# Tridiagonalisation that carries the unit column, with a signed root and PSUM-held intermediates

## Chip, cores and metric

One Trainium2 chip, 8 cores, one program on all of them; each core computes 16 of the 128 batches. The metric is the device time in microseconds of the slowest core.

## The reference

Each batch x (120 x 512) passes two blocks, each as `x = x + block(relu(layernorm(x)))`:

```python
degv = A.sum(0) + A.sum(1) - diagonal(A)
Ln = dinv[:, None] * (diag(degv) - A) * dinv[None, :]     # 120 x 120, the same for every batch
_, U = jnp.linalg.eigh(Ln)
agg = einsum('vn,bvd->bnd', U, features)
h = relu(agg @ W1 + b1)
out = h @ W2 + b2
...                                                       # attention over out gives z
return einsum('nv,bvd->bnd', U, z) + z
# second block: einsum('bnf,nm->bmf', x, adj * adj) + bias
```

All eigenvectors U of a symmetric 120 x 120 matrix are needed before most of the work on the batches can be done. The change lies in the first step of this eigensolver.

## The kernel before

Every core solves the eigenproblem by itself: it reduces the matrix to tridiagonal form with Householder reflections, finds the eigenvalues by counting signs of pivots, gets the eigenvectors from the pivots and multiplies the reflections back; layer norm and the first product of its 16 batches run beside this. Then a pipeline over the batches follows with the attention and the second block.

The tridiagonalisation is a loop of STEPS = 118 steps; step k works on the leading n = 119 - k rows and columns of A, with r = n - 1. It is written out engine by engine, and each engine runs its own list in order; semaphores join them, and `dve_steps` counts VectorE's own instructions, as an instruction that reads what the one before it wrote has to wait for it. `refl` holds columns of each step side by side: GAP_COL, D_COL, U_BESIDE, U_HAT, U_AGAIN, COLUMN_A, A_COLUMN, UNIT (an identity), ZERO. One step is:

- TensorE: the dot products (into bank 1) of COLUMN_A with six columns of refl, then A times COLUMN_A (z, bank 0), the transpose of mcol (L1286, bank 7), the projection (a product of V_COL with COLUMN_A and the unit, bank 2), the transpose of A_COLUMN (L1305, bank 3) and that of U_HAT (L1307, bank 6). Both matmuls through the helper `mm` have line L1269.
- VectorE, `reflect(k, n)`: 1/s (L437), sign (L440), the correction of z called change (by `ttr`, L377), half s signed (L446), root = 1/inv_root (L450), half sum (pair_scratch, through `stt`, L381), vcol (L381), the pair of divisors u1 and norm (u_norm, L381), guard (L460), their reciprocals (L462), U_HAT twice (L465), share (L381), the diagonal Db (L381), COLUMN_A of the next step (L381), scale_back (L475), gap (L479), D_COL (L381), GAP_COL (L485).
- ScalarE: the square root of 1/s (L1116), urow_outer (L1105), mrow_outer (L1109), U_BESIDE (L1121), each scaled by a column.
- GpSimd: mcol from GAP_COL and D_COL (L1030), A1 = A - urow_outer (L1033), A_COLUMN (L1037), A = A1 - mrow_outer (L1039).

The waits that order this: mcol waits for GAP_COL and A; L1286 for mcol; mrow_outer for L1286; A_COLUMN for A1 and mrow_outer; L1305 for A_COLUMN; gap (L479) for L1305 and Db; GAP_COL for gap. The other way round: the dot products wait for COLUMN_A; L437 for the dot products; the square root for L437; L450 for the square root; the projection for vcol; share for the projection; COLUMN_A for share. urow_outer waits for mcol and for L1307. Ahead of the loop GpSimd fills the constant tables (refl at L988, scale_back at L990), and VectorE's first instruction waits for all of them. Behind it VectorE turns the scaled off-diagonals back (L493, L494), copies the last diagonal element (L496) once A is done, and the first reciprocal of the next part is L514.

## Time and profile before

| what | value |
|---|---|
| median of 3 runs | 619.64 us (619.54 to 631.73) |
| the profiled execution | 619.32 us |
| its span, slowest core (core 3) | 617.6 us |
| spans of all 8 cores | 614.3 to 617.6 us |
| PE busy (TensorE matmul) | 422.1 us, 68% of the span |
| DVE busy (VectorE) | 541.3 us, 88% |
| ACT busy (ScalarE) | 299.0 us, 48% |
| POOL busy (GpSimd) | 227.3 us, 37% |
| granted TensorE clock, mean of the core | 0.885 |

The span is from the first to the last instruction of a core; the time of an execution is a little longer. Busy shares are means over stages with different limits. On VectorE and ScalarE an instruction can start before the one ahead of it has ended, so durations of neighbours overlap, and distances between starts say what an instruction costs in a chain.

### The profile page before, as it was taken

The page shows a single profiled execution, that of the slowest core. Times are in us where ns is not written, and L with a number is a line of the kernel's source. Part 1 is how long each engine was busy: PE and PEld are TensorE (multiplying, and loading weights), DVE is VectorE, ACT ScalarE, POOL GpSimd, SP SyncE. Part 2 cuts the span into 40 slices and gives each one's busy share as a digit, 9 for nine tenths or more (in the row PEclk, how much of TensorE's full clock was granted, in tenths as well). Part 3 has the DMA queues.
Part 4 walks back from the last instruction along what each step waited for, and adds up shares of the span by engine and source line. Part 5 has one row for each costly group of instructions (what it writes and reads, how often), then busy time and mean ns, then how long its engine had stood idle before and what let it go on. Part 6 is the DMA issues. An engine that isn't in the chain of part 4 may idle for free.

```text
span 617.6 us, 10761 instructions; the slowest of 8 cores (614.3 to 617.6 us)
## 1 busy us (share of the span) xinstructions
PE 422.1 (68%) x2334; PEld 323.9 (52%) x2334; DVE 541.3 (88%) x3653; ACT 299.0 (48%) x941; POOL 227.3 (37%) x713
## 2 busy tenths in 40 slices
PE   1898888877766655444177672760158999999993
PEld 0666666555444333222176662650046888888861
DVE  2899999999999999998998989999946888999972
ACT  0344444444444445455386571221014588777782
POOL 7344444444444444433235220001001144455433
PEclk9999999999999999999996585555558999999996
DMA  5900000000000000000000000000000001111112
GB/s 99 230 2 1 2 1 1 2 1 2 1 3 1 2 2 2 1 2 1 1 2 2 1 2 0 2 1 1 0 0 2 0 2 33 33 33 33 28 39 64
DMA packets 7104, 9.69 MB, mean 16 GB/s; under 512 B 2317, under 2 KB 2949, under 8 KB 7039
## 3 DMA queue, kind: packets, MB, share of 16 engines
q1 hardware_dynamic: 7039, 9.01, 6.0%
q14 instruction: 47, 0.39, 0.2%
q8 instruction: 18, 0.29, 0.2%
HBM read 5.07 MB, written 3.93 MB: 15 GB/s over the span
## 4 chain that ended last, share of the span: by engine, by line
DVE 52%; PE 28%; POOL 8%; ACT 6%; issue 5%; POOLq 0%; DVEq 0%; ACTq 0%
DVE inv_pivots L552 7%; PE bank L1269 7%; DVE Qt L556 6%; PE bank L1274 4%; PE bank L1275 4%; PE bank L1276 4%; DVE reflect_cols L381 3%; PE bank L1305 3%; DVE refl L381 2%; DVE u_norm L381 2%; DVE refl L465 2%; DVE reflect_cols L450 2%; DVE reflect_cols L479 2%; DVE Db L381 2%; DVE reflect_cols L437 2%
## 5 line engine op out<-in xcount | busy, mean ns | idle before, releaser
L1121 ACT ACTIVATE refl<-refl,scale_back 118x1 f32<-118x1 f32 (+58 forms) x118 | 34.7, 294 | 105.0 <-DVE scale_back L475 105.0
L1030 POOL TENSOR_SCALAR mcol<-refl 118x1 f32<-118x1 f32 (+58 forms) x118 | 33.4, 283 | 86.6 <-DVE refl L485 86.6
L552 DVE RECIPROCAL inv_pivots<-Qt 120x14 f32<-120x14 f32 x354 | 60.9, 214 | 0.3
L1286 PE MATMUL bank<-ident,mcol 118*118 118x118 f32 (+58 forms) x118 | 38.5, 326 | 30.9 <-POOL mcol L1030 28.9
L1305 PE MATMUL bank<-ident,refl 119*119 119x119 f32 (+58 forms) x118 | 38.9, 329 | 25.5 <-POOL refl L1037 21.8
L1269 PE MATMUL bank<-refl,reflect_cols 119*119 119x2 f32 (+58 forms) x236 | 42.8, 250 | 18.6 <-DVE reflect_cols L381 12.2
L1033 POOL TENSOR_TENSOR A<-A,urow_outer 118x118 f32<-118x118 f32 (+58 forms) x118 | 36.5, 309 | 50.7 <-ACT urow_outer L1105 50.7
L1269 PEld LDWEIGHTS bank<-refl,reflect_cols 119*119 119x119 f32 (+58 forms) x236 | 32.5, 192 | 39.7 <-DVE reflect_cols L381 39.7
L556 DVE TENSOR_TENSOR Qt<-Dl,inv_pivots 120x14 f32<-120x14 f32 x354 | 49.2, 174 | 0.0
L1269 PE MATMUL bank<-refl 119*119 119x6 f32 (+58 forms) x236 | 43.4, 254 | 6.3 <-DVE refl L381 3.7
L1269 PEld LDWEIGHTS bank<-refl 119*119 119x119 f32 (+58 forms) x236 | 32.6, 192 | 25.3 <-DVE refl L381 25.2
L1116 ACT ACTIVATE reflect_cols<-reflect_cols 119x1 f32<-119x1 f32 (+58 forms) x118 | 23.9, 203 | 44.6 <-DVE reflect_cols L437 41.2
L1078 POOL TENSOR_TENSOR hpL<-hp,hpH 121x512 fp32r<-121x512 f32 x16 | 22.2, 1388 | 56.1 <-ACT hpH L1244 56.1
L1269 PE MATMUL bank<-refl,A 119*119 119x1 f32 (+58 forms) x236 | 40.5, 240 | 0.0
L1109 ACT ACTIVATE mrow_outer<-bank,refl 118x118 f32<-118x118 f32 (+58 forms) x118 | 36.1, 306 | 8.8 <-PE bank L1286 2.1
L1286 PEld LDWEIGHTS bank<-ident,mcol 118*118 118x118 f32 (+58 forms) x118 | 17.4, 147 | 40.2 <-POOL mcol L1030 38.2
L1105 ACT ACTIVATE urow_outer<-bank,mcol 118x118 f32<-118x118 f32 (+58 forms) x118 | 35.8, 303 | 4.1 <-POOL mcol L1030 0.4
L1082 POOL TENSOR_TENSOR x2L<-h,x2H 120x512 fp32r<-120x512 f32 x16 | 20.6, 1285 | 46.4 <-ACT x2H L1251 46.4
L1343 PE MATMUL bank<-signs,half 120*120 120x28 bf16 x177 | 18.5, 248 | 27.9 <-ACT signs L1159 27.9
L1269 PEld LDWEIGHTS bank<-refl,A 119*119 119x119 f32 (+58 forms) x236 | 37.2, 212 | 0.0
L1305 PEld LDWEIGHTS bank<-ident,refl 119*119 119x119 f32 (+58 forms) x118 | 17.6, 149 | 35.6 <-POOL refl L1037 35.6
L1039 POOL TENSOR_TENSOR A<-A,mrow_outer 118x118 f32<-118x118 f32 (+58 forms) x118 | 36.2, 307 | 0.2 <-ACT mrow_outer L1109 0.2
(418 smaller groups left out, 1507.4 us busy)
## 6 DMA issues: line engine op xcount, KB each, us to landing
x_all<-in_x_dram SPq DMA_DIRECT2D x4, 960.0 KB, 15.7
out_dram<-o SPq DMA_DIRECT2D x16, 240.0 KB, 2.5
...
```

The source lines that it names most:

```text
L381: return dve.scalar_tensor_tensor(out=out_, in0=a, scalar=s_, in1=b, op0=op0, op1=op1)
L552: step(dve.reciprocal(inv_pivots[:, s, :], Qt[:, i - 1, s, :]))
L556: step(dve.tensor_tensor(Qt[:, i, s, :], Dl[:, i, s, :], inv_pivots[:, s, :], op=ALU.subtract))
L1030: pool.tensor_scalar(mcol[0:n, :], refl[0:n, GAP_COL, n - 1:n], -0.5, refl[0:n, D_COL, n - 1:n], ALU.mult, ALU.subtract).then_inc(nm_ready, 1)
L1033: pool.tensor_tensor(out=A1[0:n, 0:n], in0=A[0:n, 0:n], in1=urow_outer[0:n, 0:n], op=ALU.subtract).then_inc(A1_ready, 1)
L1039: pool.tensor_tensor(out=A[0:n, 0:n], in0=A1[0:n, 0:n], in1=mrow_outer[0:n, 0:n], op=ALU.subtract).then_inc(A_ready, 1)
L1105: act.activation(urow_outer[0:n, 0:n], bank[6][0:n, 0:n], ACT.Copy, scale=mcol[0:n, :]).then_inc(urow_outer_ready, 1)
L1109: act.activation(mrow_outer[0:n, 0:n], bank[7][0:n, 0:n], ACT.Copy, scale=refl[0:n, U_HAT, n - 1:n]).then_inc(mrow_outer_ready, 1)
L1121: act.activation(refl[0:r, U_BESIDE, r - 1:r], refl[0:r, U_HAT, r - 1:r], ACT.Copy, scale=scale_back[0:r, k + 1:k + 2]).then_inc(beside_re ...
L1269: return te.matmul(dst, lhsT, rhs, start=True, stop=True)
L1286: te.transpose(bank[7][0:n, 0:n], mcol[0:n, :].broadcast_to([n, n]), ident[0:n, 0:n]).then_inc(mrow_done, 1)
L1305: te.transpose(bank[3][0:n, 0:n], refl[0:n, A_COLUMN, n - 2:n - 1].broadcast_to([n, n]), ident[0:n, 0:n]).then_inc(old_diagonal_done, 1)
```

## The change

The projection multiplies V_COL with UNIT and a new plane of refl, UNIT_COLUMN, in place of COLUMN_A and UNIT. UNIT_COLUMN is COLUMN_A times inv_root, made by GpSimd between mcol and A1 as soon as the square root is there. U_HAT is the unit column times 1/u1. The divisors are half sum times inv_root plus sign, so that root (the reciprocal of inv_root) is needed in no step; the norm's reciprocal is then what scale_back was, and scale_back and its semaphore go. U_BESIDE on ScalarE waits for U_HAT alone. The half sum and the guard are written to bank 5 (PSUM); the guard is made by a tensor_scalar behind the second reciprocal and waits for the unit column. 1/u1 and 1/norm, and inv_root, are kept for all steps, in tables of their own; behind the loop the roots of all 118 steps are got by one reciprocal, and one more product is made.

```diff
-        scale_back = sb("scale_back", [N, STEPS + 1])
+        inv_u1_norm = sb("inv_u1_norm", [N, STEPS + 1, 2])
+        inv_roots = sb("inv_roots", [N, STEPS])
...
+                inv_root, half_sum, guard = inv_roots[0:n, k:k + 1], bank[5][0:n, 0:2], bank[5][0:r, 2:3]
+                inv_u1, inv_norm = (inv_u1_norm[0:n, k + 1, i:i + 1] for i in range(2))
+                unit_column = refl[0:r, UNIT_COLUMN, n - 1:n]
...
                 dve.wait_ge(root_ready, k + 1)
-                step(dve.reciprocal(root, inv_root))
                 dve.wait_ge(dve_steps, scaled)
-                step(stt(pre, inv_root.broadcast_to([n, 2]), signed_half_s, pairs, ALU.mult, ALU.add))
-                half_sum = here()
+                step(stt(half_sum, inv_root.broadcast_to([n, 2]), signed_half_s, pairs, ALU.mult, ALU.add))
+                summed = here()
                 dve.wait_ge(z_done, k + 1)
                 stt(vcol, zcol, change, inv_root, ALU.add, ALU.mult).then_inc(v_ready, 1)
-                dve.wait_ge(dve_steps, half_sum)
-                step(stt(u1_norm[0:n, k, :], root.broadcast_to([n, 2]), sign, pre, ALU.mult, ALU.add))
-                divisors = here()
-                dve.wait_ge(v_ready, k + 1)
-                step(dve.tensor_tensor(guard[0:r], deltaI[0:r, r - 1:r], vcol[0:r], op=ALU.subtract))
-                dve.wait_ge(dve_steps, divisors)
-                dve.reciprocal(reflect_cols[0:n, INV_U1:INV_NORM + 1], u1_norm[0:n, k, :]).then_inc(inv_u1_ready, 1)
+                dve.wait_ge(dve_steps, summed)
+                step(stt(u1_norm[0:n, k, :], half_sum, inv_root, sign.broadcast_to([n, 2]), ALU.mult, ALU.add))
+                dve.wait_ge(dve_steps, here())
+                dve.reciprocal(inv_u1_norm[0:n, k + 1, :], u1_norm[0:n, k, :]).then_inc(inv_u1_ready, 1)
+                dve.wait_ge(unit_ready, k + 1)
+                step(dve.tensor_scalar(guard, vcol[0:r], -1.0, deltaI[0:r, r - 1:r], ALU.mult, ALU.add))
 
                 dve.wait_ge(inv_u1_ready, k + 1)
-                dve.tensor_tensor(refl[0:r, U_HAT:U_AGAIN + 1, r - 1], am.broadcast_to([r, 2]), inv_u1[0:r].broadcast_to([r, 2]),
+                dve.tensor_tensor(refl[0:r, U_HAT:U_AGAIN + 1, r - 1], unit_column.broadcast_to([r, 2]), inv_u1[0:r].broadcast_to([r, 2]),
                                   op=ALU.mult).then_inc(u_ready, 1)
                 dve.wait_ge(proj_done, k + 1)
-                step(stt(share, inv_norm, proj[:, 0:1], proj[:, 1:2], ALU.mult, ALU.add))
+                step(stt(share, inv_norm, proj[:, 1:2], proj[:, 0:1], ALU.mult, ALU.add))
...
-                step(stt(Db[0:n, k + 1:k + 2], inv_s, proj[:, 0:1], root, ALU.mult, ALU.mult))
+                step(stt(Db[0:n, k + 1:k + 2], proj[:, 1:2], inv_norm, inv_norm, ALU.mult, ALU.mult))
...
-                stt(refl[0:r, COLUMN_A, r - 1:r], refl[0:r, U_HAT, r - 1:r], share[0:r], guard[0:r], ALU.mult, ALU.add).then_inc(a_ready, 1)
-                dve.tensor_tensor(scale_back[0:n, k + 1:k + 2], inv_norm, root, op=ALU.mult).then_inc(scale_ready, 1)
+                stt(refl[0:r, COLUMN_A, r - 1:r], refl[0:r, U_HAT, r - 1:r], share[0:r], guard, ALU.mult, ALU.add).then_inc(a_ready, 1)
...
-                dve.wait_ge(scale_ready, k + 1)
-                step(stt(refl[0:r, D_COL, r - 1:r], refl[0:r, COLUMN_A, r - 1:r], scale_back[0:r, k + 1:k + 2],
+                dve.wait_ge(a_ready, k + 2)
+                step(stt(refl[0:r, D_COL, r - 1:r], refl[0:r, COLUMN_A, r - 1:r], inv_norm[0:r],
...
-            step(dve.tensor_tensor(u1_norm[0:1, 0:STEPS + 1, 1], u1_norm[0:1, 0:STEPS + 1, 1], scale_back[0:1, :], op=ALU.mult))
+            link(dve.tensor_tensor(u1_norm[0:1, 0:STEPS + 1, 1], u1_norm[0:1, 0:STEPS + 1, 1], inv_u1_norm[0:1, :, 1], op=ALU.mult))
+            link(dve.reciprocal(inv_roots[0:1, :], inv_roots[0:1, :]))
+            step(dve.tensor_tensor(u1_norm[0:1, 0:STEPS, 1], u1_norm[0:1, 0:STEPS, 1], inv_roots[0:1, :], op=ALU.mult))
...
+                if k < STEPS:
+                    pool.wait_ge(root_ready, k + 1)
+                    pool.tensor_tensor(out=refl[0:n, UNIT_COLUMN, n - 1:n], in0=refl[0:n, COLUMN_A, n - 1:n], in1=inv_roots[0:n, k:k + 1],
+                                       op=ALU.mult).then_inc(unit_ready, 1)
...
-                act.wait_ge(scale_ready, k + 1)
+                act.wait_ge(u_ready, k + 1)
                 act.activation(refl[0:r, U_BESIDE, r - 1:r], refl[0:r, U_HAT, r - 1:r], ACT.Copy,
-                               scale=scale_back[0:r, k + 1:k + 2]).then_inc(beside_ready, 1)
+                               scale=inv_u1_norm[0:r, k + 1, 1:2]).then_inc(beside_ready, 1)
...
                 te.wait_ge(v_ready, k + 1)
-                mm(bank[2][0:n, 0:2], reflect_cols[0:n, V_COL:V_COL + 1].broadcast_to([n, n]), refl[0:n, COLUMN_A:UNIT + 1:2, n - 1]).then_inc(proj_done, 1)
+                te.wait_ge(unit_ready, k + 1)
+                mm(bank[2][0:n, 0:2], reflect_cols[0:n, V_COL:V_COL + 1].broadcast_to([n, n]), refl[0:n, UNIT:UNIT_COLUMN + 1:2, n - 1]).then_inc(proj_done, 1)
```

## Rows read from the trace of the kernel before

**Rows 1.** The page: the chain of work that ended last, by engine

```profile
DVE 52%; PE 28%; POOL 8%; ACT 6%; issue 5%; POOLq 0%; DVEq 0%; ACTq 0%
```

**Rows 2.** Timeline, n = 65: start us, duration us, instruction [idle before, releaser]

```profile
151.75 0.29 POOL L1030 TENSOR_SCALAR mcol<-refl 65x1 f32<-65x1 f32 x1 [0.65 <-DVE refl L485]
...
152.09 0.37 PE L1286 MATMUL bank<-ident,mcol 65*65 65x65 f32 x1 [0.19 <-POOL mcol L1030]
...
152.47 0.32 POOL L1033 TENSOR_TENSOR A<-A,urow_outer 65x65 f32<-65x65 f32 x1 [0.43 <-ACT urow_outer L1105]
...
152.50 0.31 ACT L1109 ACTIVATE mrow_outer<-bank,refl 65x65 f32<-65x65 f32 x1
...
152.96 0.19 POOL L1037 TENSOR_TENSOR refl<-mrow_outer,A 65x1 f32<-65x1 f32 x1 [0.17 <-ACT mrow_outer L1109]
...
153.20 0.37 PE L1305 MATMUL bank<-ident,refl 65*65 65x65 f32 x1 [0.20 <-POOL refl L1037]
...
153.61 0.21 DVE L479 TENSOR_SCALAR reflect_cols<-Db,bank 64x1 f32<-64x1 f32 x1
...
153.87 0.15 DVE L485 TENSOR_TENSOR refl<-refl,reflect_cols 64x1 f32<-64x1 f32 x1
...
154.12 0.28 POOL L1030 TENSOR_SCALAR mcol<-refl 64x1 f32<-64x1 f32 x1 [0.69 <-DVE refl L485]
```

**Rows 3.** Timeline of the same step: the instructions that go round through VectorE

```profile
151.73 0.17 DVE L437 RECIPROCAL reflect_cols<-bank 65x1 f32<-65x1 f32 x1
...
151.93 0.20 ACT L1116 ACTIVATE reflect_cols<-reflect_cols 65x1 f32<-65x1 f32 x1 [0.27 <-DVE reflect_cols L437]
...
152.24 0.19 DVE L381 SCALAR_TENSOR_TENSOR pair_scratch<-reflect_cols,bank 65x2 f32<-65x2 f32 x1
...
152.49 0.32 DVE L381 SCALAR_TENSOR_TENSOR u_norm<-reflect_cols,pair_scratch 65x2 f32<-65x2 f32 x1
...
152.62 0.38 PE L1269 MATMUL bank<-refl,reflect_cols 65*65 65x2 f32 x2 [0.15 <-DVE reflect_cols L381]
...
153.38 0.20 DVE L381 SCALAR_TENSOR_TENSOR refl<-refl,reflect_cols 64x1 f32<-64x1 f32 x1
...
154.05 0.16 DVE L437 RECIPROCAL reflect_cols<-bank 64x1 f32<-64x1 f32 x1
```

**Rows 4.** Timeline, n = 109 and n = 50: A_COLUMN's transpose and what waits for it

```profile
44.10 0.52 PE L1305 MATMUL bank<-ident,refl 109*109 109x109 f32 x1
...
44.66 0.22 DVE L479 TENSOR_SCALAR reflect_cols<-Db,bank 108x1 f32<-108x1 f32 x1
...
187.62 0.28 PE L1305 MATMUL bank<-ident,refl 50*50 50x50 f32 x1 [0.20 <-POOL refl L1037]
...
188.06 0.20 DVE L479 TENSOR_SCALAR reflect_cols<-Db,bank 49x1 f32<-49x1 f32 x1
```

**Rows 5.** Timeline, n = 14: one period of L437

```profile
262.86 0.15 DVE L437 RECIPROCAL reflect_cols<-bank 14x1 f32<-14x1 f32 x1
...
264.23 0.18 PE L1305 MATMUL bank<-ident,refl 14*14 14x14 f32 x1 [0.30 <-POOL refl L1037]
...
264.38 0.20 DVE L381 SCALAR_TENSOR_TENSOR refl<-refl,reflect_cols 13x1 f32<-13x1 f32 x1
...
264.58 0.20 DVE L479 TENSOR_SCALAR reflect_cols<-Db,bank 13x1 f32<-13x1 f32 x1
...
264.90 0.15 DVE L437 RECIPROCAL reflect_cols<-bank 13x1 f32<-13x1 f32 x1
```

**Rows 6.** Timeline ahead of the loop and behind it: constants, loop's end, first long reciprocal

```profile
5.84 1.00 POOL L988 MEMSET refl<- 120x1080 f32 x1
...
289.49 0.14 DVE L485 TENSOR_TENSOR refl<-refl,reflect_cols 1x1 f32<-1x1 f32 x1
...
290.92 0.14 DVE L496 COPY Db<-A 1x1 f32<-1x1 f32 x1 [0.80 <-POOL A L1039]
...
293.05 0.89 DVE L514 RECIPROCAL inv_sq<-sq 120x118 f32<-120x118 f32 x1
```

19 lines of the change are left out of this document (8 added, 11 removed).

## Prediction

> **What bounds the kernel now.** I read the page first, then the timeline of single steps. The page's chain puts 52% of the span on VectorE [rows 1], and the lines that it names are for the most part small instructions of the tridiagonalisation. This loop has 118 steps and ends with L485 at 289.5 us [rows 6]; everything the change touches is in it, but for some 0.3 us. So the question is what one step costs, and an instruction's time counts only if it lies on the ring of dependences that closes last. There are two rings. I take the step with n = 65.
>
> Ring G goes through GpSimd [rows 2]: mcol 151.75, its transpose on TensorE 152.09, mrow_outer on ScalarE 152.50, A_COLUMN on GpSimd 152.96, its transpose (L1305) 153.20, gap on VectorE (L479) 153.61, GAP_COL (L485) 153.87, next mcol 154.12. The intervals 0.34, 0.41, 0.46, 0.24, 0.41, 0.26 and 0.25 sum to 2.37 us. Each instruction starts at its floor: L479, for instance, starts 0.04 after the transpose it waits for (153.20 + 0.37 = 153.57).
>
> Ring V goes through VectorE [rows 3]: reciprocal L437 at 151.73, square root 151.93, half sum 152.24, divisors (u_norm) 152.49, projection on TensorE 152.62, COLUMN_A 153.38, next L437 154.05: 2.32 us.
>
> The two run level because they are coupled. The divisors' instruction takes 0.32, where the half sum before it takes 0.19, and it ends at 152.81, with GpSimd's A1 (152.47 + 0.32 = 152.79) [rows 2, 3]. It is held by GpSimd. That agrees with the Trainium skill, "SBUF — State Buffer", section "Who interferes with whom": a VectorE instruction with two SBUF inputs and a GpSimd one that reads SBUF shut each other out.
>
> What tells which ring bounds is L479. If it starts 0.04 after the end of L1305, ring G alone sets the period; what it starts later is all that a faster ring V can return. At n = 109 the distance is 44.66 - 44.62 = 0.04, at n = 50 it is 188.06 - 187.90 = 0.16, at n = 14 264.58 - 264.41 = 0.17 [rows 4, 5]. Read the same way at 114 of the 118 steps (n = 109 is of the first stage, n = 14 of the last), the mean distance is 0.04 in steps 1 to 40, 0.066 in 41 to 60, 0.079 in 61 to 80, 0.094 in 81 to 100 and 0.163 after that.
>
> **The change part by part.**
>
> The reciprocal of the root goes (L450), so the half sum starts some 0.43 after L437 instead of 0.51, and vcol and the projection 0.08 earlier.
>
> The divisors now have one SBUF tensor (the sign), the other is the half sum in PSUM; if SBUF inputs are what GpSimd holds up, 0.32 becomes 0.20. Likewise Db (now from PSUM) and COLUMN_A (guard in PSUM). The guard moves behind the second reciprocal; it lies in that one's shadow, as long as the unit column is there.
>
> scale_back goes (one VectorE instruction between COLUMN_A and L479), and the copy to U_BESIDE on ScalarE may start with U_HAT. That copy was waited for by nobody in the chain: worth 0.
>
> New ring V at n = 65, from L437 = 0: half sum 0.43, vcol 0.55, projection 0.81, its end 0.81 + 0.38 = 1.19, share 1.23. The other branch: half sum ends 0.62, divisors 0.67 to 0.87, reciprocal 0.90 to 1.06, U_HAT 1.09, share 1.18. The later counts: share 1.23 + 0.20 + 0.03 gives COLUMN_A 1.46, and from there to the next L437 it is 0.67 as now (153.38 to 154.05): 2.13, or 0.19 less than 2.32. Taken alone that would be 118 x 0.19 = 22 us.
>
> But ring G is left as it is. mcol, both transposes, mrow_outer, A_COLUMN, L479, D_COL and GAP_COL are the same instructions in the same order. The period falls only to ring G's floor: what L479 now starts beyond 0.04. By stages: 40 x 0, 20 x 0.026 = 0.5, 20 x 0.039 = 0.8, 20 x 0.054 = 1.1, and 18 x 0.123 = 2.2; together 4.6 us.
>
> In the last stage ring V has to be looked at again, as there the order of VectorE counts. At n = 14 [rows 5] the period is 264.90 - 262.86 = 2.04, COLUMN_A starts at 1.52, L479 at 1.72, next L437 at 2.04. The saved reciprocal and the shorter guard order give COLUMN_A at about 1.42; without scale_back L479 could follow at 1.55, and COLUMN_A's 0.20 and the dot products (0.30 from its end to the next L437, as 264.58 to 264.90) close ring V at 1.92. Ring G is at 2.04 - 0.13 = 1.91. So they are level, at 1.92: I take 0.12 x 18 less a little for coupling, and bring 4.6 down to 4.3.
>
> GpSimd's new instruction. It stands between mcol and A1 and waits for the square root, and L1033 waits behind it, which is on a side branch of ring G. GpSimd idles there: A1 waited 0.43 us for urow_outer in this step [rows 2]. At n = 65 the root is there at 152.13; with the longest wake-up in these rows (mrow_outer's end 152.81 to 152.96: 0.15) the unit column starts at 152.28, takes 0.19 like A_COLUMN (same kind and shape) and ends at 152.47, which is when A1 starts now. So it costs 0. TensorE's projection then has its unit column by 0.05 after, 152.52, before vcol lets it start (0.81 after L437: 152.54). Without this cover, if the instruction took 0.29 as mcol does, A1 would start 0.10 later. Ends of the range: 0 and 0.10 a step. I take 0, as A_COLUMN is the nearest row.
>
> PSUM as a place for half sum and guard. No row shows VectorE writing PSUM. From rows, reading it costs nothing: L437 reads PSUM and takes 0.17 and 0.15, the half sum, with a PSUM input, 0.19, COLUMN_A, from SBUF, 0.20 [rows 3, 5]. Bounds: -0.02 and +0.13 a step on ring V (the latter is what the divisors take now over the half sum, 0.32 - 0.19); I take 0, and it could bite only in the last 40 steps.
>
> The Trainium skill speaks against this edit: "VectorE: DVE Perf Modes", the section on the TRN2 errata, charges 120 cycles at 0.96 GHz for a PSUM source against 58 for an SBUF one. That is 0.065 us for each of two readers by an estimate from that page; the rows above do not bear it out. By the page ring V would be 0.13 longer, and the rival below would come true.
>
> Outside the loop: refl grows by a plane (1080 to 1200 columns, 1.00 us now [rows 6], so +0.10) and the second table doubles (+0.10); VectorE's first instruction waits for GpSimd's constants: +0.2. After the loop a reciprocal of 118 elements (236 take 0.89, so about 0.5) and a product (I take 0.3, between L485's 0.14 and that reciprocal) are added in a row; VectorE now idles 0.80 us there before the last diagonal element at 290.92 [rows 6]. They just fill it: +0.1.
>
> **Sum.** 4.3 - 0.3 = 4.0 us off. The profiled execution took 619.32 us (span 617.6), the median of the runs is 619.64, 0.3 above; 4.0 off these gives 615.3 and 615.6. I forecast 615.5.
>
> **The rivals.**
>
> Slower: the unit column delays A1. Place: GpSimd, between mcol and A1. It decides once A1 starts more than about 0.02 later than now, since A_COLUMN starts 0.15 after mrow_outer and 0.17 after A1. At 0.10 a step ring G grows everywhere: 615.5 + 118 x 0.10 = 627.3. For it: mcol, also one column, takes 0.29. Against: A_COLUMN takes 0.19, and the early stages have idle time around.
>
> PSUM is dear: ring V is 0.13 longer than I say. Then the last 18 steps return nothing (2.2 back) and steps 81 to 100, where I take the two rings to be within 0.13 of each other, lose their 1.1: 615.5 + 3.3 = 618.8.
>
> Ring V is the bound after all, as VectorE's 52% of the chain suggests: then 22 us go, 619.6 - 22 + 0.3 = 598. Against it: the distance of 0.04 in the first 40 steps, which leaves ring V nothing to give.
>
> The contention does not go: the divisors still take 0.32 beside A1, with their one SBUF tensor and pointer. Then ring V stays long only where A1 meets them, in the larger steps; ring G binds there anyway: 616.5.
>
> **How the numbers follow.** Forecast 0.66 (own range 614 to 617), contention stays 0.08, PSUM dear 0.11, A1 delayed 0.10, ring V bounds 0.04, 0.01 for anything else. The range reaches from 614.0 to 620.5: it leaves out ring V, most of the case of the delayed A1, and a little of the forecast. Faster by over 2% (under 607.2) 0.04; slower by over 2% (over 632) 0.02, the dear end of the delayed A1; within 2% 0.94. Two per cent is about what a measurement of this kernel can tell from no change, and the forecast is a third of it.
>
> **What would show it.** L437's period: as now in the first 40 steps, about 0.04 shorter around n = 65, 1.92 at n = 14. L479 0.04 to 0.05 behind L1305 everywhere but in the last 20 steps. Divisors 0.20 instead of 0.32. GpSimd's new instruction 0.19, and A1 starting 0.71 to 0.73 after mcol as now (152.47 - 151.75 = 0.72). It would be wrong if the period in the first 40 steps changed at all, in either way: shorter means that ring G was not the bound, longer that GpSimd is in the way.

## The result and the profile after

The changed kernel takes 617.98 us (median of 8 runs, 617.33 to 618.25), the kernel before in the same series 619.5 us (8 runs). The ratio is 0.9975, with a 95% interval from 0.9964 to 0.9986: 1.5 us faster, a quarter of a per cent. One of the runs before took 631.73, in a slower state of the chip that some executions are in, and is not in the ratio. The profiled execution took 617.72 us with a span of 615.7, against 619.32 and 617.6.

The page after has the chain of waits by engine (for [rows 1]). GpSimd's A1, which [rows 2] shows waiting, is in its groups (busy us, mean ns, idle us before it and what ended it):

```profile
DVE 40%; PE 30%; POOL 13%; issue 8%; ACT 7%; POOLq 0%; DVEq 0%; ACTq 0%
...
L1037 POOL TENSOR_TENSOR A<-A,urow_outer 118x118 f32<-118x118 f32 (+58 forms) x118 | 36.0, 305 | 22.8 <-ACT urow_outer L1109 21.6
```

VectorE's share of the chain fell from 52 to 40% while only 0.3% of the time went: most of it is now put down to other engines. What went where is told by the distance from one first reciprocal (L437, now L438) to the next, added up over 20 steps (17 in the last column) from the timeline; e11 and e20 are experiments below.

| steps | 1-20 | 21-40 | 41-60 | 61-80 | 81-100 | 101-117 | sum |
|---|---|---|---|---|---|---|---|
| before, us | 52.77 | 49.76 | 47.41 | 44.77 | 42.20 | 34.93 | 271.8 |
| after | 52.15 | 49.58 | 46.83 | 43.97 | 42.03 | 35.14 | 269.7 |
| gain | 0.62 | 0.18 | 0.58 | 0.80 | 0.17 | -0.21 | 2.1 |
| forecast gain | 0 | 0 | 0.5 | 0.8 | 1.1 | 2.2 | 4.6 |
| e11, one wait less | 52.13 | 49.91 | 47.14 | 44.03 | 41.85 | 33.58 | 268.6 |
| e20, ring G cut | 51.53 | 48.61 | 45.87 | 43.63 | 42.06 | 35.05 | 266.8 |

The forecast's 4.6 was taken down to 4.3 for coupling. The first L438 comes 0.15 later than the first L437 did (15.84 against 15.69), the last at 285.54 against 287.53. So the first 80 steps gave 2.2 us where 1.3 was forecast, and the last 37 gave nothing where 3.3 was forecast.

Single steps that are much longer than their neighbours (more below) blur the last two columns. Four of them in the changed kernel, 89, 92, 102 and 116 counted from 0, take 9.42 together, and took 8.53 before. The other 33 of the last 37 went from 68.60 to 67.75. Of these 0.85, 0.24 is one long step of the kernel before (step 84: 2.35 before, 2.11 after); the other 32 gained 0.61, or 0.02 each, where 0.054 and 0.12 were forecast.

Behind the loop, one line of the timeline is new:

```profile
288.17 0.88 DVE L492 RECIPROCAL inv_roots<-inv_roots 1x118 f32<-1x118 f32 x1
```

From the start of the last GAP_COL to that of the long reciprocal (L514, now L513) it is 3.90 (287.49 to 291.39), where it was 3.56 (289.49 to 293.05 in [rows 6]): 0.34 more, and 0.1 was forecast. Outside the loop 0.49 was lost in all, not 0.3.

The timeline after, at n = 109 (for [rows 4]), n = 65 (for [rows 2, 3]) and n = 14 (for [rows 5]). Columns: start us, duration us, instruction, idle time before it:

```profile
42.12 0.17 DVE L438 RECIPROCAL reflect_cols<-bank 109x1 f32<-109x1 f32 x1
...
43.86 0.52 PE L1310 MATMUL bank<-ident,refl 109*109 109x109 f32 x1 [0.29 <-POOL refl L1041]
...
43.87 0.20 DVE L381 SCALAR_TENSOR_TENSOR refl<-refl,reflect_cols,bank 108x1 f32<-108x1 f32 x1
...
44.41 0.22 DVE L476 TENSOR_SCALAR reflect_cols<-Db,bank 108x1 f32<-108x1 f32 x1 [0.33 <-PE bank L1310]
...
44.78 0.17 DVE L438 RECIPROCAL reflect_cols<-bank 108x1 f32<-108x1 f32 x1
...
150.66 0.16 DVE L438 RECIPROCAL reflect_cols<-bank 65x1 f32<-65x1 f32 x1
...
150.83 0.29 POOL L1029 TENSOR_SCALAR mcol<-refl 65x1 f32<-65x1 f32 x1 [0.64 <-DVE refl L482]
150.85 0.20 ACT L1120 ACTIVATE inv_roots<-reflect_cols 65x1 f32<-65x1 f32 x1 [0.78 <-DVE reflect_cols L438]
...
151.14 0.19 POOL L1033 TENSOR_TENSOR refl<-refl,inv_roots 65x1 f32<-65x1 f32 x1
...
151.17 0.22 DVE L381 SCALAR_TENSOR_TENSOR bank<-inv_roots,reflect_cols,bank 65x2 f32<-65x2 f32 x1
...
151.43 0.21 DVE L381 SCALAR_TENSOR_TENSOR u_norm<-bank,inv_roots,reflect_cols 65x2 f32<-65x2 f32 x1
151.54 0.32 POOL L1037 TENSOR_TENSOR A<-A,urow_outer 65x65 f32<-65x65 f32 x1 [0.21 <-ACT urow_outer L1109]
...
151.56 0.38 PE L1273 MATMUL bank<-refl,reflect_cols 65*65 65x2 f32 x2
...
151.98 0.22 DVE L381 SCALAR_TENSOR_TENSOR reflect_cols<-inv_u_norm,bank 65x1 f32<-65x1 f32 x1
...
152.25 0.20 DVE L381 SCALAR_TENSOR_TENSOR refl<-refl,reflect_cols,bank 64x1 f32<-64x1 f32 x1
...
152.28 0.37 PE L1310 MATMUL bank<-ident,refl 65*65 65x65 f32 x1 [0.34 <-POOL refl L1041]
...
152.69 0.21 DVE L476 TENSOR_SCALAR reflect_cols<-Db,bank 64x1 f32<-64x1 f32 x1 [0.25 <-PE bank L1310]
...
153.11 0.16 DVE L438 RECIPROCAL reflect_cols<-bank 64x1 f32<-64x1 f32 x1
...
153.20 0.28 POOL L1029 TENSOR_SCALAR mcol<-refl 64x1 f32<-64x1 f32 x1 [0.69 <-DVE refl L482]
...
260.97 0.15 DVE L438 RECIPROCAL reflect_cols<-bank 14x1 f32<-14x1 f32 x1
...
261.15 0.20 ACT L1120 ACTIVATE inv_roots<-reflect_cols 14x1 f32<-14x1 f32 x1 [0.55 <-DVE reflect_cols L438]
...
261.46 0.21 DVE L381 SCALAR_TENSOR_TENSOR bank<-inv_roots,reflect_cols,bank 14x2 f32<-14x2 f32 x1
...
262.34 0.18 PE L1310 MATMUL bank<-ident,refl 14*14 14x14 f32 x1 [0.29 <-POOL refl L1041]
...
262.48 0.19 DVE L381 SCALAR_TENSOR_TENSOR refl<-refl,reflect_cols,bank 13x1 f32<-13x1 f32 x1
...
262.66 0.20 DVE L476 TENSOR_SCALAR reflect_cols<-Db,bank 13x1 f32<-13x1 f32 x1
...
262.99 0.15 DVE L438 RECIPROCAL reflect_cols<-bank 13x1 f32<-13x1 f32 x1
```

Read at n = 65: L476 starts at 152.69, 0.04 behind the end of L1310 (152.65), as forecast. Ring G takes 2.37 (150.83 to 153.20), as before. The divisors (u_norm) take 0.21 with A1 beside them, not 0.32. GpSimd's new instruction takes 0.19, and A1 starts 0.71 after mcol. All that was forecast. The single step from L438 to L438 is 2.45 here and was 2.32, but neighbours now differ more (2.27, 2.45, 2.23 and 2.32 at n = 66 to 63; 2.43, 2.32, 2.34 and 2.30 before). The four together went from 9.39 to 9.27, 0.03 each. What was not forecast is the half sum (output bank): the square root ends at 151.05 and the half sum starts at 151.17, 0.51 behind L438, exactly where it was before, although the reciprocal that stood in front of it is gone. At n = 14 it is 0.49 behind L438 (root's end 261.35, start 261.46) and not 0.43; COLUMN_A starts at 1.51 (1.52 in [rows 5]) and not at 1.42; the period is 2.02 (2.04) and not 1.92. L476 is still 0.14 behind the end of L1310.

### The profile page after: what moved, and what is told of

Its sections match the earlier page's. It is cut to its first block, busy times and chain, and to the rows that moved or that the text cites. A ratio compares the mean times of both kernels' runs of the same rounds, so it can differ in the third digit from the quotient of the medians.

```text
span 615.7 us, 10882 instructions; the slowest of 8 cores (613.4 to 615.7 us)
## 1 busy us (share of the span) xinstructions
PE 409.6 (67%) x2334; PEld 322.1 (52%) x2334; DVE 518.0 (84%) x3419; ACT 302.9 (49%) x941; POOL 248.9 (40%) x831
## 4 chain that ended last, share of the span: by engine, by line
DVE 40%; PE 30%; POOL 13%; issue 8%; ACT 7%; POOLq 0%; DVEq 0%; ACTq 0%
DVE inv_pivots L551 7%; PE bank L1310 6%; DVE Qt L555 6%; POOL mcol L1029 4%; PE bank L1273 4%; DVE reflect_cols L476 4%; PE bank L1278 4%; PE bank L1290 4%; PE bank L1280 3%; PE bank L1279 3%; ACT mrow_outer L1113 3%; POOL refl L1041 3%; DVE refl L381 3%; ACT urow_outer L1109 2%; POOL A L1037 2%
## 5 line engine op out<-in xcount | busy, mean ns | idle before, releaser
L1120 ACT ACTIVATE inv_roots<-reflect_cols 119x1 f32<-119x1 f32 (+58 forms) x118 | 23.9, 203 | 108.1 <-DVE reflect_cols L438 108.1
L1310 PE MATMUL bank<-ident,refl 119*119 119x119 f32 (+58 forms) x118 | 38.9, 330 | 32.9 <-POOL refl L1041 32.6
L1125 ACT ACTIVATE refl<-refl,inv_u_norm 118x1 f32<-118x1 f32 (+58 forms) x118 | 34.7, 294 | 28.8 <-DVE refl L464 24.7
L1273 PE MATMUL bank<-refl 119*119 119x6 f32 (+58 forms) x236 | 39.7, 239 | 4.5 <-DVE refl L381 3.5
L1310 PEld LDWEIGHTS bank<-ident,refl 119*119 119x119 f32 (+58 forms) x118 | 17.7, 150 | 43.0 <-POOL refl L1041 42.7
L476 DVE TENSOR_SCALAR reflect_cols<-Db,bank 118x1 f32<-118x1 f32 (+58 forms) x118 | 25.0, 211 | 16.4 <-PE bank L1310 13.8
```

The source lines that it names most:

```text
L476: step(dve.tensor_scalar(gap_[0:r], Db[0:r, k + 1:k + 2], old_diagonal, -1.0, ALU.add, ALU.mult))
L1125: act.activation(refl[0:r, U_BESIDE, r - 1:r], refl[0:r, U_HAT, r - 1:r], ACT.Copy, scale=inv_u1_norm[0:r, k + 1, 1:2]).then_inc(beside_re ...
L1273: return te.matmul(dst, lhsT, rhs, start=True, stop=True)
L1310: te.transpose(bank[3][0:n, 0:n], refl[0:n, A_COLUMN, n - 2:n - 1].broadcast_to([n, n]), ident[0:n, 0:n]).then_inc(old_diagonal_done, 1)
```

## The experiments

All were timed beside the kernel before (619.28 to 619.57 us); the ratios are to it, with 95% intervals, and the changed kernel's is 0.9975. My theory after the result: the half sum has two waits in front of it (for the root, and for the signed half), and it is those that take 0.11, behind which the removed reciprocal had been hidden. Rivals: the write to PSUM is dear, GpSimd's new instruction is in the way, or ring G holds everything.

### GpSimd's instruction and PSUM

**e4**: the unit column is made twice. **e1**: the half sum goes to SBUF again.

```diff
+                    pool.tensor_tensor(out=spare_pool[0:n, k % 2:k % 2 + 1], in0=refl[0:n, COLUMN_A, n - 1:n], ...)    # e4
-                ... half_sum, guard = ..., bank[5][0:n, 0:2], bank[5][0:r, 2:3]    # e1
+                ... half_sum, guard = ..., pair_scratch[0:n, :], bank[5][0:r, 2:3]
```

> The changed kernel with GpSimd's new instruction issued twice (the second into an unused column). Theory (GpSimd's one instruction ends before A1 can start, and costs nothing; two would just reach it): the second starts 0.15 after the first and ends 0.82 after L438, where A1 starts now; A1 starts at most 0.05 later and the time is 0 to 3 us above the changed kernel. Rival (GpSimd's new work already eats up what ring V returned): every step gets 0.15 to 0.19 longer, 18 to 22 us more.

> The changed kernel with the half sum back in SBUF, guard still in PSUM. Theory P (a PSUM destination lengthens the half sum, 0.21 to 0.22 us after against 0.18 to 0.19 before, and so the start of the divisors): the half sum takes 0.18 to 0.19 again, the divisors start about 0.02 earlier after it; in the first 80 steps nothing moves as the ring through GpSimd bounds, in the last 38 steps some 0.02 to 0.03 a step, about 1 us less in all, though the divisors may be held again beside A1 (0.30). Rival (placing it in PSUM is free and its start is what counts): same time as the changed kernel within 0.3 us, half sum again 0.11 after the end of the square root.

e4: 617.73 us, 0.9972 [0.9961, 0.9983]. A second copy of GpSimd's instruction costs nothing, so the first doesn't either.

e1: 619.37 us, 0.9999 [0.9990, 1.0008]: without the half sum in PSUM 1.4 us of the gain of 1.5 are gone. Steps 61 to 80 take 44.90 instead of 43.97, which is 0.9 of it. The timeline of e1 in one of them:

```profile
174.54 0.21 DVE L382 SCALAR_TENSOR_TENSOR pair_scratch<-inv_roots,reflect_cols,bank 55x2 f32<-55x2 f32 x1
...
174.79 0.29 POOL L1038 TENSOR_TENSOR A<-A,urow_outer 55x55 f32<-55x55 f32 x1
...
174.80 0.29 DVE L382 SCALAR_TENSOR_TENSOR u_norm<-pair_scratch,inv_roots,reflect_cols 55x2 f32<-55x2 f32 x1
```

The divisors, now with two SBUF tensors, start with A1 and end with it (0.29 and 0.29). With the half sum in PSUM all 118 of them take 205 ns on average, in e1 230, and before the change 292. At n = 15 to 17, where they start 0.07 to 0.08 ahead of A1, they take 0.20 in both, so it is a start together with A1, or behind it, that costs. This bears out what the prediction cited of the Trainium skill ("SBUF — State Buffer", "Who interferes with whom").

### What the half sum waits for

**e3** puts an unused reciprocal of the root back; **e2** swaps the two waits.

```diff
                 dve.wait_ge(root_ready, k + 1)
+                step(dve.reciprocal(spare_col[0:n, :], inv_root))       # e3
                 dve.wait_ge(dve_steps, scaled)
```
```diff
-                dve.wait_ge(root_ready, k + 1)                          # e2
                 dve.wait_ge(dve_steps, scaled)
+                dve.wait_ge(root_ready, k + 1)
```

> The changed kernel with a reciprocal of the root put back ahead of the half sum, its result unused. Theory W (the removed reciprocal lay in the shadow of the second wait, so that its removal saved nothing): half sum at the same 0.11 to 0.12 after the root's end, time as the changed kernel within 0.3 us. Rival (the reciprocal did cost its 0.08 and something else, as the PSUM destination, took it back): the half sum starts 0.08 later than in the changed kernel, the last 38 steps 0.08 longer each, 3 us more.

> The changed kernel with the two waits ahead of the half sum in the other order: first for VectorE's own signed half s, last for the root. The half sum starts 0.11 us after the square root has ended, both before (behind the reciprocal, which started 0.04 after it) and after (with no reciprocal). Theory W (two waits in a row: what is released on the first is held about 0.07 more by the second): the half sum starts 0.04 to 0.06 after the root's end, the last 38 steps get 0.05 to 0.07 shorter, 2 to 2.5 us less in all. Rival (the own result it waits for, which is ready at the same moment, or the instruction itself sets the start): half sum stays at 0.10 to 0.12, time as the changed kernel within 0.3 us.

e3: 616.96 us, 0.9963 [0.9951, 0.9975]. With the reciprocal back the half sum starts 0.12 behind the root, as without it: its removal saved nothing. This kernel is even 1.0 us faster than the changed one. The timeline of e3 at n = 14 shows a part of it:

```profile
260.51 0.20 ACT L1122 ACTIVATE inv_roots<-reflect_cols 14x1 f32<-14x1 f32 x1 [0.55 <-DVE reflect_cols L439]
...
260.75 0.15 DVE L452 RECIPROCAL spare_col<-inv_roots 14x1 f32<-14x1 f32 x1
...
260.83 0.19 DVE L382 SCALAR_TENSOR_TENSOR bank<-inv_roots,reflect_cols,bank 14x2 f32<-14x2 f32 x1
...
261.07 0.20 DVE L382 SCALAR_TENSOR_TENSOR u_norm<-bank,inv_roots,reflect_cols 14x2 f32<-14x2 f32 x1
```

Behind the reciprocal the half sum takes 0.19 and the divisors start 0.24 behind it; without the reciprocal it is 0.21 and 0.26 (261.46 to 261.72), in the changed kernel and in e1 alike. So the removal made ring V 0.01 to 0.02 longer. Over the 33 ordinary ones of the last 37 steps e3 takes 67.34 instead of 67.75. The rest of its lead, 0.7, is in the four long steps (8.71 instead of 9.42).

e2: 618.2 us, 0.9980 [0.9972, 0.9989]; the half sum still starts 0.11 behind the root (151.01 + 0.20 to 151.32):

```profile
151.01 0.20 ACT L1120 ACTIVATE inv_roots<-reflect_cols 65x1 f32<-65x1 f32 x1 [0.77 <-DVE reflect_cols L438]
...
151.32 0.22 DVE L381 SCALAR_TENSOR_TENSOR bank<-inv_roots,reflect_cols,bank 65x2 f32<-65x2 f32 x1
```

The order doesn't matter. Is it the late end of the signed half, or the number of waits? **e8** makes the half sum independent of the signed half but keeps two waits, the second for an instruction long done. **e11** is e8 with the root's wait alone. **e10** leaves the half sum out. In all three the signed half is made from the sign alone and goes into the divisors, so that they leave out the second estimate of the norm.

```diff
-                step(stt(half_sum, inv_root.broadcast_to([n, 2]), signed_half_s, pairs, ALU.mult, ALU.add))
+                step(stt(half_sum, inv_root.broadcast_to([n, 2]), zeros[0:n, 0:1], pairs, ALU.mult, ALU.add))   # e8, e11
...
+                dve.wait_ge(dve_steps, scaled - 1)                      # e8 only
                 dve.wait_ge(root_ready, k + 1)
-                dve.wait_ge(dve_steps, scaled)                          # e11: ahead of vcol
```

> The changed kernel with the half sum made to wait for nothing on VectorE but the correction (done 0.30 us after L438 starts) ahead of the root; the second estimate of the norm, s times the root, is left out (the divisors take the sign twice in its place), the number of instructions is the same. Theory J (the half sum starts late because the signed half s it reads ends at 0.38 to 0.40, the moment at which the root ends, and the later of two waits in a row is only looked at once the first is through): it starts 0.04 us after the root's end and not 0.11; the last 38 steps get about 0.07 shorter each, 2 to 3 us less than the changed kernel. Rival (a root from ScalarE read by this kind of instruction always takes 0.11): no change, within 0.3 us.

> As e8_early_scalar (the second estimate of the norm left out, the same number of instructions), but the half sum has the root as its only wait; the wait for the correction stands ahead of vcol. In e2, e8 and the changed kernel it had two waits and always started 0.10 to 0.12 us after the root's end; in e9 U_HAT, given two waits, started 0.11 after the reciprocal's end where one wait gave 0.05. Theory W2 (an instruction with two waits in front of it starts about 0.07 later than with one, in whatever order and however early the other was fulfilled): the half sum starts 0.04 after the root's end; unless vcol with its two waits takes it back, the last 38 steps get about 0.07 shorter than e8's, 2 to 3 us in all. Rival (this kind of instruction reads a root from ScalarE 0.11 late): 0.11 again, time as e8.

> The changed kernel with the half sum left out: the divisors are made from the pair and the root at once, with the sign twice (this leaves out the second estimate of the norm). It takes 0.26 us out of VectorE's ring. Theory (that ring bounds only the last 38 steps, the GpSimd ring the first 80, whose floor in the last steps is about 1.9): steps 1 to 60 as in the changed kernel within 0.5 us in sum, the last 38 steps 0.08 to 0.12 shorter each; 3 to 5 us less in all. Rival (VectorE's ring counts everywhere): 118 x 0.26 = 30 us less.

e8: 618.99 us, 0.9989 [0.9978, 0.9999]: the half sum is still 0.10 to 0.11 behind the root. e11: 616.96 us, 0.9960 [0.9947, 0.9972]. The timeline of e11 at n = 14, to be held against that of the changed kernel:

```profile
261.10 0.15 DVE L438 RECIPROCAL reflect_cols<-bank 14x1 f32<-14x1 f32 x1
...
261.28 0.20 ACT L1120 ACTIVATE inv_roots<-reflect_cols 14x1 f32<-14x1 f32 x1 [0.57 <-DVE reflect_cols L438]
...
261.52 0.21 DVE L381 SCALAR_TENSOR_TENSOR bank<-inv_roots,zeros,bank 14x2 f32<-14x2 f32 x1
...
262.54 0.19 DVE L381 SCALAR_TENSOR_TENSOR refl<-refl,reflect_cols,bank 13x1 f32<-13x1 f32 x1
...
263.05 0.15 DVE L438 RECIPROCAL reflect_cols<-bank 13x1 f32<-13x1 f32 x1
```

One wait: the half sum starts 0.04 behind the root's end (261.48 to 261.52), COLUMN_A 1.44 behind L438, and the period is 1.95 instead of 2.02. So the second wait takes 0.07 in every step, and in the last 17 steps the whole of it comes back (35.14 to 33.58; 17 x 0.07 is 1.2, the rest lies in long steps, 116 above all, which is gone). Held against e8, which differs in that wait alone, the 15 ordinary ones of these steps go from 30.39 to 29.33: 0.07 each. Steps 81 to 100 return only 0.2. In the first 80 the wait gives nothing: e8 and e11 take 193.22 and 193.21. Both are 0.7 worse there than the changed kernel; in both mcol takes 294 to 295 ns on average against 284, presumably since the signed half now has two SBUF inputs and meets it.

e10: 616.39 us, 0.9953 [0.9941, 0.9965]. Leaving out the whole half sum gave 1.6 us, and again none of it in the first 80 steps. This is no upper bound, as the projection stayed where it was (below).

### Two waits elsewhere

**e9** has the guard ahead of the second reciprocal, with the unit column's wait at U_HAT. **e7** makes gap and GAP_COL one instruction behind D_COL, which then has two waits; ScalarE negates U_HAT. **e12** takes mcol's second wait away on GpSimd.

```diff
-                dve.wait_ge(unit_ready, k + 1)
+                dve.wait_ge(v_ready, k + 1)                             # e9
                 step(dve.tensor_scalar(guard, ...))
+                dve.wait_ge(dve_steps, divisors)
+                dve.reciprocal(inv_u1_norm[0:n, k + 1, :], ...)
+                dve.wait_ge(unit_ready, k + 1)
                 dve.wait_ge(inv_u1_ready, k + 1)
                 dve.tensor_tensor(refl[0:r, U_HAT:U_AGAIN + 1, r - 1], ...)
```
```diff
-                step(dve.tensor_scalar(gap_[0:r], Db[0:r, k + 1:k + 2], old_diagonal, -1.0, ALU.add, ALU.mult))
-                step(dve.tensor_tensor(refl[0:r, GAP_COL, r - 1:r], refl[0:r, U_HAT, r - 1:r], gap_[0:r], op=ALU.mult))
+                step(dve.tensor_scalar(refl[0:r, GAP_COL, r - 1:r], Db[0:r, k + 1:k + 2], old_diagonal,
+                                       refl[0:r, U_HAT, r - 1:r], ALU.add, ALU.mult))      # e7
```

> The changed kernel with the guard (still in PSUM) ahead of the second reciprocal again, where it stood before the change. Theory (behind the reciprocal it delays U_HAT: 0.05 after the reciprocal's end, against 0.03 before the change): U_HAT 0.02 earlier, the last 38 steps 0.02 shorter each, 0.5 to 1 us less. Rival (its place costs nothing, or it now delays the reciprocal): same within 0.3 us, or 0.5 us more.

> The changed kernel with the GpSimd ring made shorter: gap and GAP_COL become one VectorE instruction, D_COL is issued ahead of it, ScalarE makes the negated U_AGAIN. Between the end of A_COLUMN's transpose and mcol 0.54 us become about 0.35. Theory (that ring bounds steps 1 to 80): these steps fall to the VectorE ring, by 0.03 to 0.05 a step in steps 1 to 40, by 0.06 to 0.1 in 41 to 80, and the last 38 change by 0.02 or less: 4 to 6 us less than the changed kernel. Rival (what bounds these steps is elsewhere, as the order of TensorE's queue): under 1 us less.

> The changed kernel with mcol on GpSimd waiting for GAP_COL alone; its wait for the new A stands behind it, ahead of the unit column. mcol is on the GpSimd ring and starts 0.10 us after GAP_COL's end now. Theory W2 holds on GpSimd too: it starts 0.03 to 0.06 after, each of the first 80 steps gets 0.04 to 0.07 shorter, 3 to 5 us less than the changed kernel, and the last 38 are the same. Rival (0.10 is the way from VectorE to GpSimd, whatever the waits): same within 0.3 us.

e9: 622.05 us, 1.0045 [1.0030, 1.0059]. U_HAT, which starts 0.03 to 0.05 behind the reciprocal in the changed kernel, is 0.11 behind it here (250.44 to 250.55):

```profile
250.30 0.14 DVE L462 RECIPROCAL inv_u_norm<-u_norm 21x2 f32<-21x2 f32 x1
...
250.55 0.15 DVE L466 TENSOR_TENSOR refl<-refl,inv_u_norm 20x2 f32<-20x2 f32 x1
```

The second reciprocal itself is one place later in the queue too, so not all of the 4.1 us is the wait's. But the place that the change gives the guard is a good one. e7: 623.7 us, 1.0070 [1.0056, 1.0084]: slower, not faster. D_COL, with two waits, now starts 0.11 behind COLUMN_A's end, and TensorE's product for the dots comes late too (below); how much is due to each was not taken apart. e12: 618.49 us, 0.9984 [0.9976, 0.9993]. With one wait mcol still starts 0.10 behind GAP_COL: on GpSimd the second wait was not what took the time.

### Which ring holds which steps

**e5** puts one more small VectorE instruction ahead of COLUMN_A. **e13** is e12 with Db's wait moved from gap to COLUMN_A for 60 steps. **e15** fuses gap and GAP_COL ahead of D_COL, **e17** is e10 and **e18** e11 with that, **e19** is e18 with ScalarE's two products swapped. As they are built on e10 and e11, e17 to e19 leave out the second estimate of the norm as well.

```diff
+                step(dve.tensor_tensor(spare_col[0:n, :], inv_norm, inv_norm, op=ALU.mult))    # e5
                 dve.wait_ge(dve_steps, shared)
                 stt(refl[0:r, COLUMN_A, r - 1:r], ...)
```
```diff
+                wait(te, again_ready, k)                                # e7, e15, e17, e18, e19: ScalarE's negated U_HAT
                 te.wait_ge(a_ready, k + 1)
                 mm(bank[1][0:n, 0:6], refl[0:n, COLUMN_A, n - 1:n].broadcast_to([n, n]), ...)
```

> The changed kernel with one more VectorE instruction (unused result) between Db and COLUMN_A, so that the ring through VectorE gets about 0.12 us longer and the ring through GpSimd is as it was. Theory (two rings; the GpSimd ring bounds steps 1 to 80, the VectorE ring the rest): steps 1 to 60 take the same within 0.3 us in sum, steps 61 to 80 up to 0.8 more, the last 38 steps 0.10 to 0.12 more each: 4 to 5 us more than the changed kernel in all. Rival (VectorE's ring bounds everywhere): 118 x 0.12 = 14 us more.

> As e12_mcol_one_wait, and in the first 60 steps gap (behind A_COLUMN's transpose, on the GpSimd ring) has that one wait alone; its wait for Db is taken by COLUMN_A, which starts 0.10 later there and has 0.15 to 0.27 of room. Theory W2: gap starts 0.07 earlier after the transpose than its 0.04, so about -0.03 from the modelled end; the first 60 steps 0.05 to 0.07 shorter than in e12, 3 to 4 us less than e12. Rival (the start behind a transpose is not set by the number of waits, or COLUMN_A's delay takes it back): as e12, or up to 2 us more.

> The changed kernel with the gap and its column made by one instruction of VectorE in place of two, ahead of D_COL (ScalarE negates U_HAT, so that the sign comes out right). From the gap's start to mcol's it takes 0.07 us out of the ring through GpSimd, and unlike e7 gives D_COL only one wait. Theory (ring G holds the first 80 steps, ring V is only some 0.05 shorter there, and level with or longer than it in the last 38): the first 80 steps shorten by 0.03 to 0.06 each, the last 38 by what VectorE saves, 0 to 0.05: 614 to 616, that is 2 to 4 below the changed kernel. Rival (ring V already holds most steps): within 1 of the changed kernel, 617 to 618.6. Second rival (the extra work on ScalarE ahead of U_BESIDE is now late): above 619.

> e10 (half sum left out, and with it the second estimate of the norm) with the gap and its column fused as in e15. Both rings are now shorter. Theory (e10's first 80 steps gained nothing because ring G held them): with ring V 0.2 shorter, the full 0.07 of ring G comes back in each of 80 steps, and 0 to 0.07 in the last 38: 609 to 612, 4.5 to 7 below e10's 616.4. Rival (something else, say ScalarE's and TensorE's share of the ring, holds the first 80 steps): 615.5 to 617, as e10.

> e11 (half sum with one wait, independent of the signed half, so the second estimate of the norm is left out) with the gap and its column fused as in e15. In e11 both branches of ring V (the divisors, and vcol with TensorE's product behind it, which e10 and e17 had left where it was) lie 0.07 earlier; here 0.07 is taken out of ring G too. Theory (the first 80 steps of the changed kernel are held by ring G and by ring V's branch through TensorE within 0.05 of each other, so that neither gains alone): 0.04 to 0.07 a step against e11 in the first 80 steps, nothing in the last 38: 611.5 to 614.5. Rival (a third chain, such as TensorE's own queue, holds the first 80 steps): 616 to 618.5, as e11 or e15.

> e18 with ScalarE's two small products in the other order (U_BESIDE first, then the negated U_HAT, which TensorE's product for the dots needs). If the order matters, the product for the dots starts later in the first steps, where it comes 0.15 behind COLUMN_A: 0 to 2 above e18. If it doesn't: within 0.5 of e18.

e5: 622.72 us, 1.0053 [1.0039, 1.0066]; of the 4.6 us that its loop is longer than the changed kernel's, 2.5 lie in the first 60 steps, where 0.3 was expected (0.7 of them in two single long steps, 27 and 59); COLUMN_A comes 0.07 later there. e13: 622.99 us, 1.0058 [1.0046, 1.0070]; COLUMN_A comes 0.12 later, and the first 60 steps take 5.6 us more (54.44, 51.52, 48.21). So ring V has hardly anything to spare even there.

e15: 621.69 us, 1.0036 [1.0021, 1.0050]. e17: 618.17, 0.9977 [0.9968, 0.9986]. e18: 617.08, 0.9962 [0.9950, 0.9975]. e19: 617.26, 0.9964 [0.9951, 0.9978]. None was faster than the kernel it was built from, and e15, e17 and e18 missed the theory's numbers (609 to 616). e19 is within 0.5 of e18, so the order of ScalarE's products doesn't matter. Two things in the timelines say why these runs could not tell. The first, in e18 (n = 114):

```profile
31.57 0.28 DVE L479 TENSOR_SCALAR refl<-Db,bank,refl 113x1 f32<-113x1 f32 x1 [0.27 <-PE bank L1320]
...
31.77 0.21 DVE L382 SCALAR_TENSOR_TENSOR refl<-refl,inv_u_norm 113x1 f32<-113x1 f32 x1
...
32.08 0.29 POOL L1037 TENSOR_SCALAR mcol<-refl 113x1 f32<-113x1 f32 x1 [0.66 <-DVE refl L382]
```

The fused instruction takes 0.28, where gap takes 0.21, and the next starts 0.20 behind it. From gap to mcol it is 0.51 (31.57 to 32.08), against 0.52 in the changed kernel at the same n (31.15 to 31.67). An instruction fewer is not a shorter ring. The second, in e15 (n = 18), is a longer ring V:

```profile
257.26 0.19 DVE L382 SCALAR_TENSOR_TENSOR refl<-refl,reflect_cols,bank 17x1 f32<-17x1 f32 x1
...
257.60 0.19 PE L1282 MATMUL bank<-refl 17*17 17x6 f32 x2 [0.27 <-DVE refl L382]
```

The product for the dots starts 0.15 behind COLUMN_A's end. It does so in the last 17 steps of e7, e15, e17, e18 and e19; in those of every other kernel, the one before included, it is 0.05 to 0.06. What these five share is its second wait, for the negated U_HAT. That product of ScalarE was done 0.29 to 0.68 ahead in e15 and e17 and only 0.11 ahead at the end of e19, and the 0.15 stayed. That the number of waits alone does this on TensorE is not shown: the projection got a second wait with the change (behind the first, and long met), and starts 0.05 to 0.06 behind vcol as before. But ring V is 0.09 longer in all five, where this product doesn't wait for TensorE's queue anyway. e15's loop is 3.5 us longer than the changed kernel's, and its 33 ordinary ones of the last 37 steps take 70.04 instead of 67.75: 0.07 each. So these five say nothing on what ring G is worth.

e10 and e17 had one more flaw: the share waits for the divisors and for TensorE's projection, and these kernels left the projection where it was. In the changed kernel at n = 65 it ends at 151.94, 0.04 ahead of share (151.98).

**e20** takes TensorE's transposition out of ring G: the gap is made without the old diagonal, and so waits for A_COLUMN instead. It leaves out a term of the update, so it serves the timing alone.

```diff
-                dve.wait_ge(old_diagonal_done, k + 1)
+                dve.wait_ge(acol_ready, k + 1)
                 dve.wait_ge(dve_steps, measured)
-                step(dve.tensor_scalar(gap_[0:r], Db[0:r, k + 1:k + 2], old_diagonal, -1.0, ALU.add, ALU.mult))
+                step(dve.tensor_scalar(gap_[0:r], Db[0:r, k + 1:k + 2], zeros[0:r, 0:1], -1.0, ALU.add, ALU.mult))
```

> The changed kernel with the old diagonal left out of the gap (a zero is added in its place, so the rank-2 updates are not the right ones): VectorE waits for GpSimd's A_COLUMN there and no longer for TensorE's transposition of it (L1310), which still runs. Ring G is shorter by the transposition, 0.3 us in the first steps and 0.1 to 0.15 around step 60; ring V is as in the changed kernel. Theory (ring G holds the first 80 steps and ring V has some 0.05 to spare there): 0.03 to 0.06 a step in the first 80, nothing in the last 38, so 613.5 to 616. Rival (a third chain through TensorE's queue, or ring V itself, holds them): 617.3 to 618.5. In the last 38 steps neither expects a change; there a gain would mean that ring V does not hold them.

615.12 us, 0.9934 [0.9921, 0.9948], 2.9 below the changed kernel: by 20 steps 0.62, 0.97, 0.96, 0.34, then -0.03 and 0.09 (table). The timeline of e20 at n = 109:

```profile
41.94 0.17 DVE L438 RECIPROCAL reflect_cols<-bank 109x1 f32<-109x1 f32 x1 [0.23 <-PE bank L1273]
...
43.45 0.52 PE L1310 MATMUL bank<-ident,refl 109*109 109x109 f32 x1
...
43.69 0.20 DVE L381 SCALAR_TENSOR_TENSOR refl<-refl,reflect_cols,bank 108x1 f32<-108x1 f32 x1
...
43.88 0.21 DVE L476 TENSOR_SCALAR reflect_cols<-Db,zeros 108x1 f32<-108x1 f32 x1
...
44.52 0.17 DVE L438 RECIPROCAL reflect_cols<-bank 108x1 f32<-108x1 f32 x1 [0.23 <-PE bank L1273]
```

L476 starts before the transposition ends (43.97), and L438 waits for the dot products alone. The period is 2.58 (41.94 to 44.52) against 2.66 in the changed kernel (42.12 to 44.78). Here ring G was shortened with nothing put on ring V, and the time came down: ring G holds the first 80 steps, with ring V 0.02 to 0.05 behind (0.34 to 0.97 over 20 steps). e13 agrees: COLUMN_A 0.12 later made the first 60 steps 0.09 longer each. In steps 81 to 100 the two are nearly level, as e20 gains nothing there and e11 0.2, and in the last 17 ring V holds alone, as e11 gains and e20 doesn't.

### Single longer steps

In the changed kernel some steps are 0.15 to 0.4 longer than their neighbours: 54, 62, 75, 89, 92, 102 and 116, counted from 0. In one of them VectorE waits for nothing that the trace shows:

```profile
256.57 0.21 DVE L476 TENSOR_SCALAR reflect_cols<-Db,bank 16x1 f32<-16x1 f32 x1 [0.35 <-issue]
```

**e16** puts eight more memsets (and their waits) at the head of VectorE's queue.

```diff
             step(dve.memset(tiny[:, :], 1e-30))
+            for _ in range(8):
+                dve.wait_ge(dve_steps, here())
+                step(dve.memset(tiny[:, :], 1e-30))
```

> The changed kernel with eight more memsets of a constant ahead of all of VectorE's work; the loop's instructions are the same, only further back in VectorE's queue. Theory (the single steps of the loop that are 0.15 to 0.4 longer, with VectorE idle for nothing that the trace shows, come at places of the queue and not at places of the work): they move to other steps, some of them go or come, the total changes by up to 0.7 either way after the 0.5 of the memsets themselves is taken off: 617.5 to 619.2. Rival (they belong to the work of those steps): they stay at steps 54, 62, 75, 89, 92, 102 and 116.

618.78 us, 0.9989 [0.9980, 0.9998]; the loop starts 1.05 later and is 0.2 shorter. The long steps 62, 75, 89 and 116 are gone, 1, 28 and 115 are new, and 54, 92 and 102 have stayed. So some belong to the place in the queue and some don't. Step 54 is n = 65, where TensorE's transposition takes 0.37 against 0.31 at n = 64. In e3 89 and 116 are gone (2.04 and 2.00 instead of 2.32 and 2.37), which is 0.65 of its 1 us. That those which move are a matter of how instructions reach VectorE was not shown.

## Why the prediction was wrong

The forecast was 615.5 us. What it said of the first 80 steps came out in most points, but the gain was 1.5 us, not 4.0.

**The step that failed: "the reciprocal of the root goes (L450), so the half sum starts some 0.43 after L437 instead of 0.51".** It starts at 0.51 at n = 65 and 0.49 at n = 14. I took the distance to be that of an instruction ahead in the queue; it is that of an instruction with two waits (e2, e8: 0.10 to 0.11; e11: 0.04). This is 0.08 of ring V. The removal even cost 0.01 to 0.02, as without the reciprocal the divisors start 0.26 behind the half sum and with it 0.24 (e3).

**The same ring, second term: from share to COLUMN_A, 0.23.** It is 0.27 (151.98 to 152.25): Db stands between the two, and each takes its own 0.13 or 0.14. The kernel before has the same 0.27, in the step of [rows 3]:

```profile
153.11 0.20 DVE L381 SCALAR_TENSOR_TENSOR reflect_cols<-reflect_cols,bank 65x1 f32<-65x1 f32 x1
...
153.24 0.21 DVE L381 SCALAR_TENSOR_TENSOR Db<-reflect_cols,bank 65x1 f32<-65x1 f32 x1
...
153.38 0.20 DVE L381 SCALAR_TENSOR_TENSOR refl<-refl,reflect_cols 64x1 f32<-64x1 f32 x1
```

The 0.67 from COLUMN_A to the next first reciprocal held (152.26 to 152.93 in e20, at n = 64). So ring V at n = 65 is 1.59 (150.66 to 152.25) + 0.67 = 2.26, not 2.13, and at n = 14 2.02, not 1.92.

**The sum.** Two terms rested on these: 1.1 for steps 81 to 100 and 2.2 after that. They measured 0.17 and -0.21, and without the long steps 0.02 a step. Reading L479's distance behind L1305 as "all that a faster ring V can return" was sound there as an upper bound (in the first 40 steps more came back than it allowed, see below); the return needs a ring V that is faster, and at n = 14 it went from 2.04 to 2.02. There L476 isn't held by scale_back any more, but by its own second wait: Db ends at 262.55 and it starts 0.11 later.

**What held.** L476's 0.04 behind L1310 in the first 80 steps; the terms 0.5 and 0.8 (measured 0.58 and 0.80); the end of the contention, with 0.21 for 0.20; GpSimd's 0.19 at no cost (e4); 0.15 ahead of the loop, where 0.2 was forecast.

**A small term outside the loop.** The reciprocal of 118 elements was put at 0.5, as "236 take 0.89". The row of [rows 6] has 118 on each partition, and the new one took 0.88. With it the part behind the loop is 0.34 longer, not 0.1.

**What came on top: the first 40 steps, forecast 0, gave 0.8.** That, by the prediction's own mark, was wrong. 0.42 of it are the second and third step (2.87 and 2.80 before, 2.63 and 2.62 after): in the first of them COLUMN_A, with the guard in SBUF, started together with GpSimd's A at 20.14 and was held for 0.45, and it now takes 0.20. That cause is read from the traces; no run put the guard back. e1 loses 0.22 in the first 20 steps.

**The rivals.** "PSUM is dear" comes nearest in number (618.8) and is wrong as a cause. Writing the half sum to PSUM costs 0.01 (on average 218 ns, in e1 209; the 191 of the kernel before is behind a reciprocal, as the 199 of e3), and e1 shows that PSUM brings 1.4 us. The Trainium skill's figure of 120 cycles for a PSUM source ("VectorE: DVE Perf Modes", TRN2 errata) is not seen here: at n = 15 to 17, where A1 starts 0.07 to 0.08 behind them, the divisors take 0.20 with the half sum in PSUM and 0.20 with it in SBUF (e1). "The unit column delays A1" fell with e4; "ring V bounds after all" is true of the last 17 steps, but hardly anything had made that ring shorter.
